# Factorisation stage: two wide adds, one normalisation over six groups, low halves in two operations, and new orders on four engines

## What was changed

- GpSimd adds groups 0-1 to groups 2-3, and then groups 4-5, in two operations of 1024 columns; `acc` has two halves and two copies instead of four. TensorE's sum takes both halves of `acc` and no longer group 5 of `hf` (four matmuls, as before).
- The normalisation is one operation over all six groups; the low halves are one over groups 0 to 3 and one over groups 4 and 5.
- `sum_back` reads the clamped sum in SBUF where it read the PSUM bank, and the next reconstruction in that bank waits for the clamp (`s_clamp`) where it waited for `s_back`. The sum's bank is that of buffer 0 (groups 0 and 3) where it was that of buffer 1.
- The lists of steps of GpSimd, ScalarE, VectorE and TensorE have new orders. The drains in a slot of TensorE's list are those of `recon_far` 2 and `corr_far` 2; they were those of `recon_far` 1, `recon_far` 2 and `corr_far` 1.

```diff
@@ -158,12 +158,13 @@
         nh, nl = (t[:, :].rearrange("p (g h c y) -> p g h c y", g=GROUPS, h=2, c=BC) for t in (nh_flat, nl_flat))
         yy = [sb(f"yy{i}", [128, B_COLS]) for i in range(RING)]
         low_c = sb("low_c", [128, 2])
-        acc = [sb(f"acc{c}", [128, A_COLS]) for c in range(LANES)]
+        acc = [sb(f"acc{u}", [128, 2, A_COLS]) for u in range(SETS)]
         sr = [sb(f"sr{c}", [128, A_COLS]) for c in range(LANES)]
         sc, sy = (sb(n, [128, A_COLS]) for n in ("sc", "sy"))
         P1 = [ctx.enter_context(nc.psum_tensor(f"nn_P1{i}", [128, 2, 512], F32)) for i in range(3)]
         P2 = ctx.enter_context(nc.psum_tensor("nn_P2", [128, 2, 512], F32))
-        PS = P1[1][:, 0, :]
+        SPARE = 3
+        PS = P1[SPARE % 3][:, 0, :]
 
         zeroed = sem("zeroed")
         w_turned, w_copied, mask_step, mask_done = map(sem, ("w_turned", "w_copied", "mask_step", "mask_done"))
@@ -171,10 +172,13 @@
         h_stored = [sem(f"h_stored{c}") for c in range(LANES)]
         go = sem("go")
         UNIT = (slice(0, 2), slice(2, 4), slice(4, 6))
+        NORM = (slice(0, 6),)
+        LOWS = (slice(0, 4), slice(4, 6),)
+        within = lambda units, g: [n for n, u in enumerate(units) if u.start <= g.start and g.stop <= u.stop][0]
         recon, weighed, logged, nu_hi, nu_back, nu_lo = map(sem, ("recon", "weighed", "logged", "nu_hi", "nu_back", "nu_lo"))
         recon_half, corr_half = map(sem, ("recon_half", "corr_half"))
         ratio, h_raw, summed, total, s_clamp, s_log, s_inv, s_back, s_refined = map(sem, ("ratio", "hraw", "summed", "total", "sclamp", "slog", "sinv", "s_back", "s_refined"))
-        h_norm, h_hi, h_lo = ([sem(f"{what}{n}") for n in range(len(UNIT))] for what in ("h_norm", "h_hi", "h_lo"))
+        h_norm, h_hi, h_lo = ([sem(f"{what}{n}") for n in range(len(units))] for what, units in (("h_norm", NORM), ("h_hi", UNIT), ("h_lo", LOWS)))
         block = ctx.enter_context(nc.Block())
         Pv = [p[:, :, 0:B_COLS // 2] for p in P1]
         half = lambda t: t.rearrange("p (b n) -> p b n", b=2)
@@ -215,7 +219,7 @@
                     e.dma_start(xs[c][:, g, :, :], x_dram[j:j + 2, g].rearrange("i p n -> p i n")).then_inc(x_loaded[c], 16)
 
             def store_h(e, c, r):
-                for n in range(len(UNIT)):
+                for n in range(len(NORM)):
                     e.wait_ge(h_norm[n], ROUND * (r + 1) - LANES + c + 1)
                 j = 2 * (LANES * r + c)
                 for g in range(GROUPS):
@@ -249,31 +253,36 @@
                                pattern=[[GC, 8], [0, GC]], channel_multiplier=-1).then_inc(mask_done, 1)
 
             def start_h(e, u, n):
-                g = UNIT[n]
+                g = LOWS[n]
                 e.memset(hh[u][:, g, :].bitcast(F32), hi)
                 e.memset(hl[u][:, g, :].bitcast(F32), lo).then_inc(h_lo[n], 1)
 
             @only
-            def add(e, i, g):
-                need(e, h_raw, 3 * i + g // 2 + 1)
-                if g > 1:
-                    need(e, summed, 4 * i + g - 1)
-                a, h = acc[lane(i)], hf[lane(i)]
-                e.tensor_tensor(a[:, :], (a[:, :] if g > 1 else h[:, 0, :]), h[:, g, :], ALU.add).then_inc(summed, 1)
+            def add(e, i, q):
+                a, h = acc[i % SETS], hf[lane(i)]
+                need(e, h_raw, 3 * i + q + 1)
+                if q == 1:
+                    need(e, total, i - SETS + 1)
+                    e.tensor_tensor(a[:, :, :], h[:, 0:2, :], h[:, 2:4, :], ALU.add).then_inc(summed, 1)
+                else:
+                    need(e, summed, 2 * i + 1)
+                    e.tensor_tensor(a[:, :, :], a[:, :, :], h[:, 4:6, :], ALU.add).then_inc(summed, 1)
 
             @only
             def normalise(e, i, n):
-                g, h = UNIT[n], hf[lane(i)]
+                g, h = NORM[n], hf[lane(i)]
                 need(e, s_refined, i + 1)
                 e.tensor_tensor(h[:, g, :], h[:, g, :], sr[lane(i)][:, :].unsqueeze(1).broadcast_to((128, g.stop - g.start, A_COLS)), ALU.mult).then_inc(h_norm[n], 1)
 
             @only
             def low(e, i, n):
-                g, u = UNIT[n], i % SETS
+                g, u = LOWS[n], i % SETS
                 if final(i):
                     return
                 if not last(i):
-                    need(e, h_hi[n], i + 1 - LANES * (i // ROUND))
+                    for m, part in enumerate(UNIT):
+                        if within(LOWS, part) == n:
+                            need(e, h_hi[m], i + 1 - LANES * (i // ROUND))
                     e.tensor_tensor(hl[u][:, g, :], hf[lane(i)][:, g, :], hh[u][:, g, :], ALU.subtract).then_inc(h_lo[n], 1)
                 elif last(i + SETS):
                     need(e, recon, 6 * (i + SETS) + g.stop)
@@ -283,14 +292,12 @@
                     e.sem_inc(h_lo[n], 1)
 
             def step(b):
-                normalise(pool, at(b, 2), 1); add(pool, at(b, 1), 3); add(pool, at(b, 1), 4); low(pool, at(b, 3), 2); add(pool, at(b, 0), 1)
-                low(pool, at(b, 3), 1); low(pool, at(b, 2), 0); normalise(pool, at(b, 1), 0); normalise(pool, at(b, 1), 2)
-                add(pool, at(b, 0), 2)
+                normalise(pool, at(b, 2), 0); add(pool, at(b, 0), 1); low(pool, at(b, 2), 1); add(pool, at(b, 0), 2); low(pool, at(b, 2), 0)
 
             for u in range(SETS):
-                for n in range(len(UNIT)):
+                for n in range(len(LOWS)):
                     start_h(pool, u, n)
-            for b in range(SLOTS + 3):
+            for b in range(SLOTS + 2):
                 step(b)
 
         @block.scalar
@@ -312,7 +319,7 @@
             def split(e, i, n):
                 if not last(i):
                     g, u = UNIT[n], i % SETS
-                    need(e, h_norm[n], i + 1)
+                    need(e, h_norm[within(NORM, g)], i + 1)
                     need(e, recon, 6 * (i + SETS) + g.stop)
                     e.activation(hh[u][:, g, :], hf[lane(i)][:, g, :], ACT.Copy).then_inc(h_hi[n], 1)
 
@@ -333,12 +340,12 @@
                 e.activation(sy[:, :], sy[:, :], ACT.Exp, scale=-1.0).then_inc(s_inv, 1)
 
             def step(b):
-                logarithm(act, at(b, 1), 2); nu_high(act, at(b, 1), 2); split(act, at(b, 4), 2); logarithm(act, at(b, 1), 3)
-                nu_high(act, at(b, 1), 3); logarithm(act, at(b, 1), 4); nu_high(act, at(b, 1), 4); split(act, at(b, 3), 0)
-                split(act, at(b, 3), 1); logarithm(act, at(b, 1), 5); nu_high(act, at(b, 1), 5); clamp_sum(act, at(b, 2))
-                log_sum(act, at(b, 2)); exp_sum(act, at(b, 2)); logarithm(act, at(b, 0), 0); nu_high(act, at(b, 0), 0)
-                logarithm(act, at(b, 0), 1); nu_high(act, at(b, 0), 1)
-            for b in range(SLOTS + 4):
+                logarithm(act, at(b, 0), 0); nu_high(act, at(b, 0), 0); logarithm(act, at(b, 0), 1); nu_high(act, at(b, 0), 1)
+                split(act, at(b, 3), 2); logarithm(act, at(b, 0), 2); nu_high(act, at(b, 0), 2); split(act, at(b, 3), 1)
+                split(act, at(b, 3), 0); logarithm(act, at(b, 0), 3); nu_high(act, at(b, 0), 3); logarithm(act, at(b, 0), 4)
+                nu_high(act, at(b, 0), 4); logarithm(act, at(b, 0), 5); nu_high(act, at(b, 0), 5); clamp_sum(act, at(b, 1))
+                log_sum(act, at(b, 1)); exp_sum(act, at(b, 1))
+            for b in range(SLOTS + 3):
                 step(b)
 
         @block.vector
@@ -386,7 +393,7 @@
             @only
             def sum_back(e, i):
                 need(e, s_inv, i + 1)
-                e.scalar_tensor_tensor(sc[:, :], PS, S_LOW, sy[:, :], ALU.max, ALU.mult).then_inc(s_back, 1)
+                e.scalar_tensor_tensor(sc[:, :], sc[:, :], S_LOW, sy[:, :], ALU.add, ALU.mult).then_inc(s_back, 1)
 
             @only
             def refine_sum(e, i):
@@ -394,12 +401,12 @@
                 e.scalar_tensor_tensor(sr[lane(i)][:, :], sc[:, :], 2.0, sy[:, :], ALU.subtract, ALU.mult, reverse0=True).then_inc(s_refined, 1)
 
             def step(b):
-                nu_low(dve, at(b, 1), 4); weigh(dve, at(b, 1), 5); update(dve, at(b, 1), 0); residual(dve, at(b, 1), 5)
-                weigh(dve, at(b, 0), 0); nu_low(dve, at(b, 1), 5); sum_back(dve, at(b, 2)); refine_sum(dve, at(b, 2))
-                residual(dve, at(b, 0), 0); update(dve, at(b, 1), 1); weigh(dve, at(b, 0), 1); nu_low(dve, at(b, 0), 0)
-                weigh(dve, at(b, 0), 2); residual(dve, at(b, 0), 1); nu_low(dve, at(b, 0), 1); residual(dve, at(b, 0), 2)
-                weigh(dve, at(b, 0), 3); nu_low(dve, at(b, 0), 2); update(dve, at(b, 1), 2); weigh(dve, at(b, 0), 4)
-                residual(dve, at(b, 0), 3); nu_low(dve, at(b, 0), 3); residual(dve, at(b, 0), 4)
+                update(dve, at(b, 2), 2); weigh(dve, at(b, 1), 3); nu_low(dve, at(b, 1), 2); weigh(dve, at(b, 1), 4)
+                residual(dve, at(b, 1), 3); nu_low(dve, at(b, 1), 3); weigh(dve, at(b, 1), 5); update(dve, at(b, 1), 0)
```

(39 more changed lines are left out.)

## The computation

```python
def nnmf_conv(x, w):
    wp = jnp.abs(w)
    wp = wp / jnp.maximum(wp.sum(axis=(1, 2, 3), keepdims=True), EPS)
    wt = transpose_kernel(wp, HEADS)
    x = x / jnp.maximum(x.sum(axis=1, keepdims=True), EPS)
    h = jnp.full((x.shape[0], cout, x.shape[2], x.shape[3]), 1.0 / cout, x.dtype)
    def step(h, _):
        recon = conv2d(h, wt, HEADS)             # 3x3, 6 groups
        nu = x / jnp.maximum(recon, EPS)
        h = h * conv2d(nu, wp, HEADS)
        h = h / jnp.maximum(h.sum(axis=1, keepdims=True), EPS)
        return (h, None)
    h, _ = lax.scan(step, h, None, length=ITERS)  # ITERS = 25
    return h
```

## Where the time went without the edit

| what | before |
|---|---|
| median time of three runs | 6062.61 us |
| profiled execution, its own time | 6051.74 us |
| profiled execution, span | 6049.8 us |
| busy over the span: PE, DVE, ACT, POOL | 5729.4, 5175.7, 3761.8, 4716.4 us |
| mean granted clock | 0.989 |
| POOL add L262, acc and hf, 600 of | 1277 ns |
| POOL add L262, hf and hf, 200 of | 1274 ns |
| POOL low half L277, 576 of | 2289 ns |
| DVE weigh L361, residual L367, nu_low L372, 1200 each of | 793, 798, 789 ns |
| DVE update L384, 576 of | 1216 ns |

### Its profile

One profiled execution on the slowest core, in us unless ns is written; L12 is line 12 of the kernel. 1 busy time (PEld: TensorE's weight loads), 2 busy tenths in 40 slices (PEclk: granted clock), 3 DMA queues, 4 the chain that ended last, 5 costly groups with the idle time before them and its releaser, 6 DMA issues. The chain is left out here.

```text
span 6049.8 us, 225204 instructions
## 1 busy us (share of the span) xinstructions
PE 5729.4 (95%) x97595; PEld 3689.0 (61%) x97595; DVE 5175.7 (86%) x7405; ACT 3761.8 (62%) x5466; POOL 4716.4 (78%) x2820
## 2 busy tenths in 40 slices
PE   6999999999959999999999999999999999997998
PEld 2444444444447777777777777777777777774443
DVE  5667666767679999999999999999999999996777
ACT  2555555555436666666666666666666666664776
POOL 2444444444329999999999998999999999996777
PEclk9999999999989999999999999999999999998999
DMA  1111111111110000000000011000000000002221
GB/s 36 46 47 49 52 45 51 45 51 45 48 59 3 3 3 3 3 3 3 3 3 3 3 54 44 3 3 3 3 3 3 3 3 3 3 3 73 81 88 53
DMA packets 115617, 157.29 MB, mean 26 GB/s; under 512 B 30512, under 2 KB 79952, under 8 KB 114768
## 3 DMA queue, kind: packets, MB, share of 16 engines
q1 hardware_dynamic: 114768, 144.37, 8.2%
HBM read 53.67 MB, written 52.79 MB: 18 GB/s over the span
## 5 line engine op out<-in xcount | busy, mean ns | idle before, releaser
L427 PE MATMUL nn_P<-nn_hh,fw_w 64*64 64x256 f16 x38400 | 1761.1, 271 | 83.9 <-issue 28.8
L427 PEld LDWEIGHTS nn_P<-nn_hh,fw_w 64*64 64x64 f16 x38400 | 1202.2, 106 | 533.4 <-issue 327.4
L304 ACT ACTIVATE nn_yy<-nn_P 128x612 f32<-128x612 f32 x1200 | 814.0, 678 | 1121.9 <-DVE nn_P L361 1115.8
L434 PE MATMUL nn_P<-nn_nh,nn_w 64*64 64x512 f16 x19200 | 1468.7, 377 | 43.3 <-issue 12.7
L268 POOL TENSOR_TENSOR nn_hf<-nn_hf,nn_sr 128x1024 f32<-128x1024 f32 x600 | 1411.7, 2366 | 20.6 <-DVE nn_sr L394 20.6
L277 POOL TENSOR_TENSOR nn_hl<-nn_hf,nn_hh 128x1024 f16<-128x1024 f32 x576 | 1309.8, 2289 | 0.0
L427 PE MATMUL nn_P<-nn_hl,fw_w 64*64 64x256 f16 x19200 | 1079.2, 270 | 12.6 <-issue 12.1
L367 DVE TENSOR_TENSOR nn_P<-nn_P,nn_nh 128x612 f32<-128x612 f32 x1200 | 957.7, 798 | 70.8 <-ACT nn_nh L309 58.5
L361 DVE SCALAR_TENSOR_TENSOR nn_P<-nn_P,nn_xs 128x612 f32<-128x612 f32 x1200 | 952.2, 793 | 28.4 <-PE nn_P L427 25.6
L372 DVE SCALAR_TENSOR_TENSOR nn_nl<-nn_P,nn_nh 128x612 f16<-128x612 f32 x1200 | 946.9, 789 | 20.7
L309 ACT ACTIVATE nn_nh<-nn_yy 128x612 f16<-128x612 f32 x1200 | 856.4, 714 | 37.9
(11 more groups left out here) (226 smaller groups left out, 7680.1 us busy)
## 6 DMA issues: line engine op xcount, KB each, us to landing
xn_scratch<-at_xb SPq DMA_DIRECT2D x128, 114.8 KB
nn_xs<-xn_scratch SPq DMA_DIRECT2D x48, 306.0 KB, 4.9
at_x<-in_x SPq DMA_DIRECT2D x32, 384.0 KB, 3.7
x_scratch<-at_x SPq DMA_DIRECT2D x64, 192.0 KB, 2.1
h_scratch<-nn_hf SPq DMA_DIRECT2D x48, 256.0 KB, 3.2
ml_xt<-x_scratch SPq DMA_DIRECT2D x32, 384.0 KB, 4.1
ml_ht<-h_scratch SPq DMA_DIRECT2D x128, 96.0 KB
out<-ml_ot SPq DMA_DIRECT2D x64, 192.0 KB, 3.3
```

Source lines behind the costliest of these rows:

```text
L304: e.activation(half(yy[k % RING][:, :]), Pv[k % 3], ACT.Ln).then_inc(logged, 1)
L427: return pe.matmul(out[:, 0:AC, rows_y] if near else out[:, 1:BC, rows_y], w1[rows, wp, a, k, cols], (hh, hl)[dp][u][rows, k, 256 * h:256 ...
L434: return pe.matmul(P2[cols, g % 2, :], w2[rows, wp, a, g, cols], src[:, :, 0:AC, :] if near else src[:, :, 1:BC, :], start=start, stop=Fal ...
```

## Measured

The edit cost 11.9% of the run time.

The changed kernel takes 6784.06 us (6780.48 to 6787.73) against 6063.63 us before, each the median of four runs: the ratio is 1.1191, with a 95% interval of 1.1178 to 1.1205. It is 720 us slower, 3.6 us in each of 200 slots.

The account below looks back on a forecast made before the run. It took the ring of TensorE and VectorE as the bound, POOL close behind. Gains of 0.30 and 0.1 us, against up to 0.25 us more VectorE work, were netted at 0.3 us a slot, 60 us over 200: 6000 us (5920 to 6080).

Parts of the forecast that it names:

- The ring of TensorE and VectorE sets the pace, with POOL close behind: In each slot of the kernel before, TensorE and VectorE waiting on each other set the time of about 18.7 us.
- POOL loses about 0.8 us of its 18.7: On GpSimd, five operations a slot instead of ten save about 0.19 us fixed cost each; worth little by itself.
- A drain costs 0.30 us, and one of three goes: In TensorE's list, block starts across a drain lie 0.52 us apart against 0.22; one drain fewer saves 0.30 us.
- the 0.1 us given to the bank and the sum: The sum's bank comes back earlier and the sum no longer waits in its middle: 0.1 us gained.
- sum_back becomes an operation with all operands in SBUF, as refine_sum is at 943 ns, so VectorE has up to 0.25 us more: On VectorE, sum_back goes from 689 ns towards 943 ns, up to 0.25 us against about 0.65 us idle a slot.
- The strongest way to the other side: the new orders themselves, some 0.4 us a slot, 6140 us: Paired reconstructions want low halves sooner; TensorE waits 0.4 us a slot more than saved: 6140 us; chance of slower 0.21.

## Afterwards

### Why the prediction was wrong

The prediction was 6000 us with a range of 5920 to 6080; measured were 6784 us. The direction was wrong and the mechanism behind the loss was not in it.

The main cause: VectorE's sum_back, the first of the two operations that refine the reciprocal of the sum (refine_sum is the second), got both of its inputs in SBUF and stands, in the new orders, where GpSimd runs its 6.7 us normalisation. Such an instruction is held until the GpSimd operation under way ends. sum_back's records have a mean of 4.23 us where 0.69 us is its work, and with refine_sum the pair takes 4.92 us a slot instead of 1.52: 680 us by the lengths of the records, where the kernel lost 720. The runs gave back less: with the two instructions moved in VectorE's list to where GpSimd makes shorter operations the kernel took 6321 us, 463 us less, and with both left out 6154 us, 630 us less, of which 280 us are their work. In both VectorE waits longer for TensorE instead, 313.8 and 434.4 us before it weighs the reconstructions, where it was 173.9. The other way round, the kernel before with nothing changed but sum_back's operand, from PSUM to SBUF, took 6504 us instead of 6058. It is the second SBUF input that counts: in the changed kernel 737 residuals and nu_lows, which read one operand from PSUM, lie wholly inside a normalisation, and none takes more than 0.81 us.

The Trainium skill says of this, in "SBUF — State Buffer", section "Who interferes with whom", that "A DVE instruction with two SBUF inputs contends with a GpSimd instruction that reads SBUF", and in "Summary: rules for kernel authors" that the one of the two that issues second is blocked until the first finishes. The traces agree: sum_back ends 0.55 us after the normalisation in 193 of 195 slots, whenever it started, and where sum_back comes first GpSimd's add grows from 2361 to 2739 ns.

Why the wait lengthens the slot can be worked out from the changed kernel's timeline. From the end of update 2, the last of the slot's three updates of h (2219.50), GpSimd makes the second add, the low half of four groups and the normalisation, to 2232.66. sum_back ends at 2233.22, and from there VectorE makes refine_sum, two weighs, update 1 and six more to the next update 2, which starts at 2240.61 and ends at 2241.83. That is a closed ring of 22.3 us, where the slot was 18.7. It keeps itself in place: sum_back starts 9.0 us after update 2 ends, and the normalisation covers 6.4 to 13.2 us after it. In the other slots the start varies, 8.7 to 9.9 us in the middle 80%, and stays well inside.

Point by point:

- "The ring of TensorE and VectorE sets the pace, with POOL close behind" fits the kernel before: with its normalisation alone made wide GpSimd lost 65 us of work and the time fell by 11 us. In the changed kernel it no longer held, as the ring above runs through GpSimd and VectorE.
- "POOL loses about 0.8 us of its 18.7" was right in kind: its busy time fell from 4716 to 4485 us over 200 slots, 1.2 us a slot. (Five operations fewer at 0.19 us each would be 0.95 us, and not 0.8.) The gain bought nothing: GpSimd now stands idle for 814 and 273 us before its two adds, waiting for updates.
- "A drain costs 0.30 us, and one of three goes" has the price right: block starts across a drain are still 0.53 us apart against 0.22. What it would save could not show, as TensorE waits 3.42 us for update 1 in the same slot. No run separates the 0.1 us given to the bank and the sum. Together these terms, less up to 0.25 us for sum_back, make 0.15 to 0.4 us a slot; the forecast took 0.3.
- "sum_back becomes an operation with all operands in SBUF, as refine_sum is at 943 ns, so VectorE has up to 0.25 us more" is the step that failed. The 943 ns was read as the price of an operand in SBUF. It was 691 ns of work and a wait of the same kind, only short: refine_sum's records in the kernel before run from 691 to 2695 ns, and 103 of the 104 that are over 0.8 us end 0.55 us after one of GpSimd's low halves. So the term was put at 0.25 us a slot at most, and measured 3.40. With sum_back's operand alone changed in the kernel before, the pair took 2.31 us more and the kernel 6504 us.
- "The strongest way to the other side: the new orders themselves, some 0.4 us a slot, 6140 us" named a loss that exists, but not the large one. With sum_back and refine_sum left out the new orders still take 6154 us, with 1.4 us less VectorE work a slot. The reason given for it, that the low halves would be wanted sooner, is not what that trace shows: its gaps over 0.4 us ahead of a reconstruction add up to only some 15 us from 1900 to 5500 us.

Neither part of the main cause is enough to fix alone, in the new orders. With sum_back back on the PSUM bank the kernel took 6677 us, as refine_sum, whose operands the change didn't touch, fell into the same normalisation (3665 ns). With the normalisation in three operations it took 6713 us, as the pair then waited for two of them (2039 and 2642 ns).

What stays open is the second loss, at least 98 us, that the new orders and wide operations have without any such wait. In the kernel without the two instructions TensorE stops inside its blocks of matmuls, where no semaphore is waited for: gaps over 0.4 us between the starts of matmuls of one block, less 54 ns each, add up to 218 us from 1900 to 5500 us, against 64 us in the kernel before. The difference is of the size of the loss, but no run takes these gaps away, so it is a correlation.

Open too is the clock's share. From 1900 to 5500 us TensorE's granted clock was 0.95 in the changed kernel, 0.99 with the two instructions moved, 1.00 without them and 1.00 in the kernel before, so part of what those two runs gave back may be clock. The 446 us that the operand alone costs in the kernel before hold none of it: there the clock stayed at 1.00.

### What to carry to other kernels

When a change moves an operand of a VectorE instruction from PSUM to SBUF, count its SBUF inputs, and look at what GpSimd runs at that place: with two, the price is what is left of GpSimd's operation, on top of VectorE's own work. Read minimum and maximum of a fixed-size operation beside its mean; a minimum of 691 ns and a maximum of 2695 ns say that it waits inside its own record, where no column of idle time shows it. Wide GpSimd operations are cheaper in themselves (65 us here), but each one holds such a VectorE instruction for longer. So place VectorE's instructions with two SBUF inputs where GpSimd is idle or its operation is short, and not two in a row.

### What the runs showed of the hardware

- The wait is inside the record. sum_back's 845.7 us stand as busy time, and VectorE looks 93 to 95% busy while it does a sixth less work.
- The held instruction ends 0.55 us after the GpSimd operation ends (0.545 to 0.555 us in 193 slots of the changed kernel), where the work alone takes 0.68 to 0.69 us.
- VectorE instructions with one input in PSUM and one in SBUF are not held: inside the 6.7 us normalisation nu_low keeps its 0.79 us, and sum_back with its PSUM operand its 0.68 us.
- At a boundary between two GpSimd operations the waiting VectorE instruction gets in and GpSimd's next operation is the longer for it: with the normalisation in three, the second of them takes 2.86 us where it takes 2.37 us undisturbed. A second VectorE instruction right behind loses to that operation: 2.73 us for refine_sum.
- It works the other way too. Where sum_back starts first, GpSimd's second add takes 2739 ns instead of 2361.
- TensorE can stop in the middle of a block. In the kernel without sum_back and refine_sum the last two of eight matmuls come 1.6 us late:

```profile
2228.83 0.42 PE L435 MATMUL nn_P<-nn_hl,fw_w 64*64 64x256 f16 x6
2230.85 0.30 PE L435 MATMUL nn_P<-nn_hl,fw_w 64*64 64x256 f16 x2 [1.60 <-issue]
```

The DMA view of the same kernel from 2226 to 2232 us, in 40 slices of 0.15 us, has a single packet, on the instruction queue:

```profile
DMA  0000000000000004000000000000000000000000
...
q8 instruction: 1, 0.02, 1.2%
```

It starts at about 2228.3, and the stop ends some 2.5 us later. Over 1900 to 5500 us 173 such stops of more than 0.6 us are found in that kernel and 55 in the kernel before. In both they end a median of 2.5 us after the start of the last packet of that queue (all of them 2.0 to 3.0 us), though those packets come only every 5.4 us or so. So the stops go together with packets of the instruction queue. It is not the number of packets, 647 in that kernel and 668 in the kernel before. That they bring TensorE's instructions, and that TensorE stands for want of them, is not shown, and why the new orders meet more stops was not tried.
- The granted clock of TensorE over the span fell from 0.989 to 0.958. The records have it at 1.00 (2.4 GHz) or 0.50 (1.2 GHz), and the mean is 0.93 in the changed kernel's window from 3640 us, where TensorE is busy for 81.88 of 100 us and stands for up to 4.0 us at a time. It was 1.00 in that window before. A TensorE that is less busy doesn't always lose clock: with sum_back's operand alone changed it is busy for 89.10 of 100 us in that window, where it was 96.64, and the clock stays at 1.00.
